# One instruction for a tile's first four groups of one-hots, register loads under the reciprocal, and two small jobs on ScalarE, in a graph and expert layer

## The chip, the core and the metric

The kernel runs on one core of one Trainium2 chip. The metric is the device time of one execution in microseconds. A core has a matrix engine (TensorE, PE in the rows), a vector engine (VectorE, DVE), an engine for activations and scaled copies (ScalarE, ACT), a general engine that also issues indirect DMAs (GpSimd, POOL) and a queue engine that issues plain DMAs (SyncE, SP). Each runs its own program in order; they wait for one another through semaphores.

## The reference

`x` is 6250 nodes by 256 features, `src` and `dst` are 100,000 edges, sorted by `dst`.

```
xn  = layernorm(x)
gnn = segment_sum((xn @ W + b)[src], dst) / max(deg, 1)
mix = linear attention over all nodes, 8 heads, feature map elu+1, then @ wo + bo
x   = x + gnn + mix
h   = layernorm(x)
logits = h @ gate_w + gate_b;  e = argmax;  prb = softmax(logits)[e]
y   = (relu(h @ w1[e] + b1[e]) @ w2[e] + b2[e]) * prb     # 8 experts, capacity 977 rows each
out = x + nan_to_num(y)
```

## The kernel before, in words

Nodes are cut into 49 tiles of 128. After a first part (layernorm of all tiles, a table of normed rows in memory, the attention's key sums) one loop runs over the tiles, and all engines go through it side by side, each with its own `step(t)`.

The graph sum of a tile goes over groups of 512 edges. GpSimd gathers four times 128 rows of a group (L566), VectorE compares the edges' targets with the tile's node numbers and so makes four 128x128 one-hot matrices in one 128x512 instruction (L1291), and TensorE multiplies them with the gathered rows into `pA` and counts degrees in `pD` (L875, L878). The targets are sorted with a density that falls, so tile 0 has some 28 groups, tiles around 15 have four or five, and the last have three or four. Of a tile's groups VectorE makes up to four early (`early`, one tile ahead, in a loop over registers), and the others, `late`, at the start of the tile's own step, as slots of the ring of four come free. `load_ends` (L1304) reads a tile's first, early and last group into registers.

VectorE's step t: late one-hots, degrees of tile t (L1359 to L1365), load of the ends, node numbers moved on by 128 (L1331), early one-hots of tile t+1, sum of the tile's two halves (L1371), output row of tile t-1 (`node_out`, L1397, which waits for `pX` of TensorE), placing of tile t-2's rows among the experts (`place`, L1430 to L1441), a plan for the next expert job (L1448 to L1458), attention shares (L1349 reciprocal, L1351), next queries (L1340), residual of tile t (L1382, releases `tb_ok`), routing of tile t-1 (L1411 to L1420, L1417 releases `nmx_ok`), and the last part of an expert job, `post` (L1469 to L1483).

An expert job is 128 routed rows. The job of number j = t-10 is prepared in step t: rows are loaded (L392), normed on ScalarE (L714), turned, put through the hidden layer on TensorE (L975) and ScalarE (L730), through the second layer (L966) in step t+1, and finished by `post(j)` on VectorE in step t+1. Its output bias `b2` is broadcast into the single buffer `b2r`. SyncE's step t loads, in this order: stores and rows, the next residual tile (L363, after `tb_ok` of VectorE's step t), both halves of the next job's `w1`, 512 KB each (L402), and then the bias of job t-10, 128 KB (L410), once `post` has read the bias before it (`y_sb`). `post(j)` waits for that bias one step later.

ScalarE's step t, in order: `ready` (L680), queries (L692), divisor (L698), `job_rows` (L714), `deviation` (L703), `hidden(t-10)` (L730), `softmax(t-1)` (L708, after `nmx_ok`), `columns(t)` (L722, copies turned tiles out of `pT` and releases `t_sb`). TensorE's step t+1 begins with `project_sum(t)` (L940 to L944 and L953, L954), which waits for `t_sb` and ends in `px_ps`, for which `node_out` of VectorE's step t+1 waits.

Behind the last tile a second, short loop works off the jobs that are left; there ScalarE runs `job_rows`, `hidden`, `columns` per job.

Of the kernel before, what the change touches and what calls it, by code (L numbers as in the profile page):

```python
# [24 lines left out]
G = 4  # L25
# [48 lines left out]
def gps_block(nc, x, src, dst, gnn_w, gnn_b, wq, bq, wk, bk, wv, bv, wo, bo,  # L74
# [8 lines left out]
    with ExitStack() as ctx:  # L83
# [43 lines left out]
        def part_of(n):  # L127
# [53 lines left out]
        dst_t = sb("dst_t", [P, ECP])  # L181
# [12 lines left out]
        ends = sb("ends", [1, 3, NT], I32)  # L194
# [11 lines left out]
        mask = sb("mask", [P, 1])  # L206
        cnt = sb("cnt", [P, 1])
# [11 lines left out]
        sd = sb("sd", [P, 1])  # L219
        tok = sb("tok", [P, 1])  # L220
# [21 lines left out]
          row_stored row_free scat_done plan_ok tail_ok w1a_in w1b_in b2_in j_in j_free xj_ok h0_ps h1_ps h_sb y_ps y_sb  # L242
# [210 lines left out]
        def _(g):  # L453
# [14 lines left out]
            g.memset(empty[:, C_TOK:ROW].bitcast(I32), N).then_inc(S["rows_z"], 1)  # L468
# [132 lines left out]
        def _(a):  # L601
# [115 lines left out]

# [16 lines left out]
            def step(t, turn=True, work=True):  # L734
# [34 lines left out]
            hidden(end)  # L769


        @block.tensor
        def _(pe):
# [85 lines left out]
            pe.sem_inc(S["oh_slots"], OQ)  # L859

            with pe.register("held") as at_r, pe.register("pair") as pair_r, pe.register("now") as now_r, pe.register("last") as last_r:
                pe.reg_mov(at_r, 0)
                pe.reg_mov(pair_r, 1)
# [4 lines left out]
                def add(f, final):  # L868
                    n = pe.snap(pair_r)
                    pe.wait_ge(S["relayed"], f + 1)  # L870
                    pe.sem_inc(S["pe_hold"], 1)
                    pe.wait_ge(S["oh_ready"], n + 1)
# [26 lines left out]
                def sum_some():  # L899

                    now, last = pe.snap(now_r), pe.snap(last_r)
                    with pe.If(now < last):
                        add(now, False)
                        pe.reg_add(now_r, now_r, 1)
                        pe.sem_inc(S["pe_hold"], 1)

                def sum_rest():

                    now, last = pe.snap(now_r), pe.snap(last_r)
                    with pe.If(now < last):  # L910
                        with pe.Fori(now, last) as f:
                            add(f, False)
                        pe.sem_inc(S["pe_hold"], 1)
                    add(last, True)
# [180 lines left out]
        def _(v):  # L1095
# [21 lines left out]
            def edge_limits():  # L1117
# [3 lines left out]
                c(v.tensor_reduce(cmax[:, :], edge_f(0), AX, ALU.max))  # L1121
                c.mark(v.tensor_scalar(wts[0:1, :], iota_row[0:1, 0:NX + 1], -1.0, float(NX + 1), ALU.mult, ALU.add))
# [143 lines left out]
            c(v.tensor_copy(tok[:, :], chunk_id[:, 0:1]))  # L1266
# [11 lines left out]
            K = {"agg_c": 4, "share_c": 1, "x1_c": 2, "tb_c": 1, "route_c": 8, "place_c": 10, "tile_c": 1, "plan_c": 8, "post_c": 6}  # L1278
# [332 lines left out]
```

## Time and profile before

| what | value |
|---|---|
| time, median of 3 (lowest, highest) | 1618.26 us (1616.02, 1620.2) |
| the profiled execution: its time | 1618.89 us |
| its span, first to last instruction | 1617.1 us |
| PE busy | 1176.4 us, 73% |
| DVE busy | 956.2 us, 59% |
| POOL busy | 920.2 us, 57% |
| ACT busy | 508.6 us, 31% |
| mean granted TensorE clock | 0.867 |
| chain that ended last, by engine | DVE 30%, issue 24%, PE 18%, POOL 11%, DVEq 9%, ACT 3% |

The shares are means over stages with different limits, so no row of the table says by itself what a change is worth. "issue" in the chain is time in which an engine waited for nothing that the profile shows; DVEq is register loads and address arithmetic in VectorE's own queue. The loop over tiles runs from the degrees of tile 0, at 282.9 us, to those of tile 48, at 1454.2 us.

### The profile page before, as it was taken

The page shows a single profiled execution, that of the slowest core. Times are in us where ns is not written, and L with a number is a line of the kernel's source. Part 1 is how long each engine was busy: PE and PEld are TensorE (multiplying, and loading weights), DVE is VectorE, ACT ScalarE, POOL GpSimd, SP SyncE. Part 2 cuts the span into 40 slices and gives each one's busy share as a digit, 9 for nine tenths or more (in the row PEclk, how much of TensorE's full clock was granted, in tenths as well). Part 3 has the DMA queues.
Part 4 walks back from the last instruction along what each step waited for, and adds up shares of the span by engine and source line. Part 5 has one row for each costly group of instructions (what it writes and reads, how often), then busy time and mean ns, then how long its engine had stood idle before and what let it go on. Part 6 is the DMA issues. An engine that isn't in the chain of part 4 may idle for free.

```text
span 1617.1 us, 34137 instructions
## 1 busy us (share of the span) xinstructions
PE 1176.4 (73%) x5864; PEld 792.9 (49%) x5865; DVE 956.2 (59%) x3464; ACT 508.6 (31%) x1337; POOL 920.2 (57%) x963
## 2 busy tenths in 40 slices
PE   3777773555565566778788878888888888887885
PEld 2455551222232233555565655555666655566774
DVE  6853331333344464666777777777777777776544
ACT  3822220011112122333334333344344333334331
POOL 4547776677777776777766666564554464201110
PEclk9579997766777787999999999999998898998998
DMA  7493337433333344455455545444444454323452
GB/s 221 160 261 96 103 103 249 145 108 109 106 106 111 111 120 158 146 169 171 147 162 159 158 158 153 147 147 129 154 147 140 139 160 144 114 85 103 137 156 68
DMA packets 141731, 228.88 MB, mean 142 GB/s; under 512 B 29856, under 2 KB 86723, under 8 KB 141618
## 3 DMA queue, kind: packets, MB, share of 16 engines
q0 software_dynamic: 42800, 115.65, 23.6%
q1 hardware_dynamic: 89134, 103.26, 20.8%
q10 hardware_dynamic: 9684, 8.93, 1.8%
q14 instruction: 98, 0.80, 0.2%
q8 instruction: 15, 0.25, 0.1%
HBM read 194.65 MB, written 34.81 MB: 142 GB/s over the span
## 4 chain that ended last, share of the span: by engine, by line
DVE 30%; issue 24%; PE 18%; POOL 11%; DVEq 9%; ACT 3%; DMA 2%; ACTq 2%; POOLq 1%; SPq 0%
POOL shared L566 10%; DVE shared L1349 4%; PE pY L966 4%; PE pH L975 3%; PE pA L875 3%; PE pH L854 3%; DVEq L1304 2%; DVEq L1299 2%; ACTq L673 2%; DMA shared<-table,idx 1%; DVE shared L1480 1%; DVE shared L1469 1%; DVE shared L1478 1%; DVE shared L1483 1%; DVE stats L1401 1%
## 5 line engine op out<-in xcount | busy, mean ns | idle before, releaser
L566 POOL DMA_INDIRECT shared<-table,idx x784 | 770.9, 983 | 317.1 <-issue 255.9
L875 PE MATMUL pA<-shared,onehot 128*128 x976 | 304.4, 419 | 206.0 <-POOLq L546 104.6
L875 PEld LDWEIGHTS pA<-shared,onehot 128*128 x976 | 97.1, 100 | 419.1 <-issue 343.5
L1291 DVE TENSOR_TENSOR onehot<-tile_iota,dst_t 128x512 f32 x244 | 160.7, 693 | 142.5 <-PE pD L878 100.9
L966 PE MATMUL pY<-w2s,shared 128*128 x832 | 194.9, 388 | 21.8 <-ACT shared L730 17.0
L975 PEld LDWEIGHTS pH<-shared 128*128 128x128 f32 x1664 | 193.9, 192 | 2.6
L975 PE MATMUL pH<-shared 128*128 128x128 f32 x1664 | 194.2, 275 | 0.0
L966 PEld LDWEIGHTS pY<-w2s,shared 128*128 128x128 f32 x832 | 157.9, 195 | 44.9 <-issue 24.6
L680 ACT ACTIVATE shared<-pA,rdeg 128x256 f32<-128x256 f32 x49 | 23.2, 473 | 459.7 <-DVE rdeg L1365 447.2
L519 POOL DMA_INDIRECT rows<-rows_sb,row_at x49 | 50.6, 1033 | 199.8 <-issue 199.8
L730 ACT ACTIVATE shared<-pH,b1s 128x128 f32<-128x128 f32 x416 | 116.0, 374 | 122.7 <-PE pH L975 107.8
L1359 DVE CUSTOM_DVE_ANT_1 pD<-pD,ident 128x512 f32<-128x512 f32 x49 | 34.3, 700 | 188.0 <-PE pD L881 151.6
L506 POOL DMA_INDIRECT out_dram<-shared,jtok x52 | 51.6, 992 | 134.1 <-issue 134.1
L878 PE MATMUL pD<-onehot,c 128*128 x244 | 101.5, 416 | 0.0
L940 PE MATMUL pX<-wgs,shared 128*128 128x264 f32 x98 | 48.1, 584 | 62.4 <-ACT shared L722 59.1
L1349 DVE RECIPROCAL shared<-shared 128x256 f32<-128x256 f32 x49 | 85.9, 1753 | 8.4 <-issue 5.8
L921 PE MATMUL pQ<-xts,wqs 128*128 (+1 forms) x392 | 64.2, 314 | 23.7 <-issue 23.7
L692 ACT ACTIVATE shared<-pQ,bqs 128x128 f32<-128x128 f32 x196 | 55.7, 369 | 74.2 <-PE pQ L929 49.0
L708 ACT ACTIVATE lg<-lg,sc 128x8 f32<-128x8 f32 x49 | 14.7, 301 | 198.2 <-DVE sc L1417 198.2
L854 PE MATMUL pH<-shared,w2s 128*128 128x257 f32 (+1 forms) x196 | 53.0, 394 | 26.1 <-DVE w2s L1276 26.1
L944 PE MATMUL pX<-shared 128*128 128x264 f32 x196 | 71.0, 500 | 0.0
L921 PEld LDWEIGHTS pQ<-xts,wqs 128*128 128x128 f32 x392 | 55.7, 219 | 24.2 <-issue 23.9
(270 smaller groups left out, 1788.1 us busy)
## 6 DMA issues: line engine op xcount, KB each, us to landing
shared<-in_L_ffn_w_dram SPq DMA_DIRECT2D x104, 512.0 KB
shared<-table,idx POOLq DMA_INDIRECT x784
w2s<-in_L_ffn_w_dram ACTq DMA_DIRECT2D x8, 1024.0 KB, 16.0
rows<-rows_sb SPq DMA_DIRECT2D x7, 1040.0 KB, 14.1
shared<-rows SPq DMA_DIRECT2D x52, 130.0 KB
shared<-in_L_ffn_b_dram SPq DMA_DIRECT2D x52, 128.0 KB
shared<-in_x_dram SPq DMA_DIRECT2D x12, 512.0 KB, 9.2
table<-w2s SPq DMA_DIRECT2D x12, 512.0 KB, 3.0
```

Of the source, the lines that this page charges most:

```text
L566: g.indirect_dma_start(gathered[:, s * G + j, :], None, table[:, :], bass.IndirectOffsetOnAxis(ap=idx[:, q * G + j:q * G + j + 1], axis=0) ...
L692: ins = a.activation(out_[:, k * P:(k + 1) * P], pQ[:, k * P:(k + 1) * P], f, bias=bqs[:, k:k + 1])
L730: ins = a.activation(hs[:, h * FC // 2 + c, :], ph[:, c * P:(c + 1) * P], ACT.Relu, bias=b1s[:, bass.ds(e * FC + h * FC // 2 + c, 1)])
L854: ins = pe.matmul(gp[k][:, 0:DX], kr[0:rows_n, b, k * P:(k + 1) * P], xall[0:rows_n, t, :], start=False, stop=last)
L875: m = pe.matmul(pA[:, :], onehot[:, n % OQ, j, :], gathered[:, (f % RQ) * G + j, :], start=False, stop=stop)
L878: m = pe.matmul(pD[:, :], ones16, onehot[:, n % OQ, :, :].rearrange("p g n -> p (g n)"), start=False, stop=False)
L921: ins = pe.matmul(pQ[:, m * P:(m + 1) * P], wqs[:, k, m * P:(m + 1) * P], xts[:, bass.ds(t, 1), k, :].rearrange("p t n -> p (t n)"), start ...
L944: ins = pe.matmul(pX[:, 0:GW], qn[:, m * P:(m + 1) * P], ms[:, m, :], start=False, stop=(m == DK - 1))
L966: ins = pe.matmul(pY[:, 0:D], hs[:, c, :], w2s[:, bass.ds(e * FC * D + c * D, D)], start=(c == 0), stop=(c == FC - 1))
L975: ins = pe.matmul((pH0, pH1)[h][:, c * P:(c + 1) * P], w1b[:, h, k, c * P:(c + 1) * P], xjt[:, k * P:(k + 1) * P], start=(k == 0), stop=(k ...
L1291: v.tensor_tensor(onehot[:, n % OQ, :, :], tile_iota[:, :].rearrange("p (a n) -> p a n", a=1).broadcast_to([P, G, P]), dst_t[:, bass.ds(ch ...
L1349: k(v.reciprocal(qn, qn))
```

## The change

Six edits, all on VectorE or moved from it to ScalarE, with what they need on TensorE.

1. `early` becomes one 128x2048 instruction that always makes four groups, also where the tile has fewer. `oh_ready` counts one for it, and TensorE counts a tile's early groups as one and the others singly, with a few more registers and branches (`late_group`, two loops in `sum_rest`).
2. The next tile's ends are loaded two steps ahead between the reciprocal and the multiply in `shares`; `take_ends` moves registers.
3. The job's bias is scaled by the gate probability on ScalarE (`job_bias`, in place), behind `hidden`, and `post` takes product and sum in one instruction; the separate multiply (L1472 of before) goes.
4. The copy of rstd and -mean*rstd into the row (L1415 of before) moves into `softmax` on ScalarE.
5. `place` has two instructions fewer; the token number is kept as a float in the row.
6. `mask`, `cnt` and `sd` become columns of one small tile.

SyncE's program is not changed.

```diff
             def softmax(t):
                 a.wait_ge(S["nmx_ok"], t + 1)
+                a.sem_inc(S["act_hold"], 1)
+                a.activation(rows_sb[:, t % RB, C_RSTD:C_NMR + 1], rn[:, :], ACT.Copy)
                 a.activation(lg[:, 1, :], lg[:, 0, :], ACT.Exp, bias=sc[:, 4:5], accum_out=sc[:, 5:6]).then_inc(S["ex_ok"], 1)
...
+            def job_bias(j):
+                a.wait_ge(S["b2_in"], j * 16 + 16)
+                a.sem_inc(S["act_hold"], 1)
+                a.activation(b2r, b2r, ACT.Copy, scale=jrow[:, j % JB, C_PRB:C_PRB + 1]).then_inc(S["b2_ok"], 1)
...
                 if work:
                     hidden(t - T0)
+                    job_bias(t - T0)
                 if inner or 1 <= t <= NT:
                     softmax(t - 1)
                 columns(t, inner or t < NT, turn)
...
             with a.Fori(0, n - 1) as i:
                 job_rows(i + (J0 + 1))
                 hidden(i + J0)
+                job_bias(i + J0)
                 columns(i + END, False, True)
...
                 def early():
-                    one_hots(v.snap(first_r), v.snap(mid_r), wait=False)
+                    ch = v.snap(first_r)
+                    v.tensor_tensor(onehot[:, :, :, :].rearrange("p q g n -> p (q g) n"),
+                                    tile_iota[:, :].rearrange("p (a n) -> p a n", a=1).broadcast_to([P, EARLY * G, P]),
+                                    dst_t[:, bass.ds(ch % EQ * G, EARLY * G)].rearrange("p (g a) -> p g a", a=1).broadcast_to([P, EARLY * G, P]),
+                                    ALU.is_equal).then_inc(S["oh_ready"], 1)
...
                 def next_tile(t):
-                    load_ends(t + 1)
                     v.wait_ge(S["oh_ready"], v.snap(pair_r))
                     v.sem_inc(S["dve_hold"], 1)
+                    v.reg_add(used_r, used_r, size_r)
+                    take_ends()
...
-                    k(v.reciprocal(qn, qn))
+                    k.mark(v.reciprocal(qn, qn))
+                    if not isinstance(t, int) or t + 2 < NT:
+                        load_ends(t + 2)
+                    k.wait()
...
-                    k.mark(v.tensor_copy(rows_sb[:, t % RB, C_RSTD:C_NMR + 1], rn[:, :]))
...
-                    v.wait_ge(S["b2_in"], j * 16 + 16)
+                    v.wait_ge(S["b2_ok"], j + 1)
                     v.sem_inc(S["dve_hold"], 1)
-                    v.tensor_tensor(y1, pY[:, 0:D], b2r, ALU.add).then_inc(S["y_sb"], 1)
+                    v.scalar_tensor_tensor(y1, pY[:, 0:D], jrow[:, j % JB, C_PRB:C_PRB + 1], b2r, ALU.mult, ALU.add).then_inc(S["y_sb"], 1)
                     v.wait_ge(S["y_sb"], j + 1)
                     v.sem_inc(S["dve_hold"], 1)
-                    k(v.tensor_scalar(y1, y1, jrow[:, j % JB, C_PRB:C_PRB + 1], None, ALU.mult))
...
                 def sum_rest():
-                    now, last = pe.snap(now_r), pe.snap(last_r)
-                    with pe.If(now < last):
-                        with pe.Fori(now, last) as f:
+                    now, mid, last = pe.snap(now_r), pe.snap(mid_r), pe.snap(last_r)
+                    pe.reg_alu(mid_r, mid_r, last_r, ALU.min)
+                    early = pe.snap(mid_r)
+                    with pe.If(now < early):
+                        with pe.Fori(now, early) as f:
                             add(f, False)
                         pe.sem_inc(S["pe_hold"], 1)
+                    pe.reg_alu(now_r, now_r, mid, ALU.max)
+                    late = pe.snap(now_r)
+                    with pe.If(late < last):
+                        with pe.Fori(late, last) as f:
+                            pe.reg_add(pair_r, pair_r, 1)
+                            add(f, False)
+                        pe.sem_inc(S["pe_hold"], 1)
+                    late_group(mid, last)
                     add(last, True)
```

ScalarE, the second half of a step of the loop with a job, from the hidden layer's last activations on, before:

```order
L730 ISA
L730 ACTIVATE shared<-pH,b1s 128x128
L708 ACT_TABLE_LOAD
L708 ACTIVATE lg,sc<-lg,sc 128x8 [waits nmx_ok]
L722 ACTIVATE shared<-pT 128x512 [waits t_ps]
```

And the same place of the changed kernel, whose L736 is the hidden layer, L722 the bias, L707 the copy into the row and L728 the columns:

```order
L736 ACTIVATE shared<-pH,b1s 128x128
L720 ISA
L722 ISA [waits b2_in]
L722 ACTIVATE shared<-shared 128x256
L707 ISA [waits nmx_ok]
L707 ACTIVATE rows_sb<-rn 128x2
L708 ACT_TABLE_LOAD
L708 ACTIVATE lg,sc<-lg,sc 128x8
L728 ACTIVATE shared<-pT 128x512 [waits t_ps]
```

Two instructions now stand between the hidden layer and the table load for Exp, and the first of them waits for the bias.

VectorE, from the reciprocal of the degrees to the sum of the halves, before (L1304 load of the ends, L1331 node numbers, L1299 the loop over early groups):

```order
L1365 RECIPROCAL rdeg<-deg 128x2
L1304 ISA
L1304 TENSOR_LOAD ends
L1331 TENSOR_SCALAR tile_iota<-tile_iota 128x128
L1308 ISA
L1299 UNCONDITIONAL_BRANCH
L1299 ISA
L1291 ISA
L1291 TENSOR_TENSOR onehot<-tile_iota,dst_t 128x512
L1295 ISA
L1299 COMPARE_AND_BRANCH
L1371 SCALAR_TENSOR_TENSOR shared<-pA,rdeg,shared 128x256
```

And after, where L1375 is the node numbers and L1347 the one instruction:

```order
L1412 RECIPROCAL rdeg<-deg 128x2
L1372 ISA
L1375 TENSOR_SCALAR tile_iota<-tile_iota 128x128
L1346 ISA
L1347 TENSOR_TENSOR onehot<-tile_iota,dst_t 128x2048
L1351 REGISTER_ALU
L1418 SCALAR_TENSOR_TENSOR shared<-pA,rdeg,shared 128x256
```

The load and the loop's branches are gone from here; the load now stands behind the 128x256 reciprocal.

## Rows read from the trace of the kernel before

**Rows 1.** Busy time by stretch: window, PE, PEld, DVE, ACT, POOL busy, clock, DMA.

```profile
500.00:700.00 200.00, 134.49 (x624) 77.48 (x622) 109.11 (x394) 52.60 (x124) 146.55 (x153) 0.82 0.45 134
...
900.00:1100.00 200.00, 168.17 (x947) 121.88 (x947) 146.07 (x543) 78.62 (x198) 119.09 (x123) 0.95 0.49 150
```

**Rows 2.** The gathers in the page's groups: busy, mean ns of one, idle before.

```profile
L566 POOL DMA_INDIRECT shared<-table,idx x784 | 770.9, 983 | 317.1 <-issue 255.9
```

**Rows 3.** Timeline of VectorE, step 28: start us, us, instruction, idle before.

```profile
1031.10 0.23 DVE L1331 TENSOR_SCALAR tile_iota<-tile_iota 128x128 f32<-128x128 f32 x1 [0.96 <-issue]
1031.82 2.54 DVE L1291 TENSOR_TENSOR onehot<-tile_iota,dst_t 128x512 f32 x4 [0.49 <-DVE tile_iota L1331]
...
1034.74 0.42 DVE L1397 TENSOR_TENSOR rows_sb<-pX,shared 128x256 f32 x1
...
1042.94 0.48 DVE L1382 SCALAR_TENSOR_TENSOR shared<-shared,mask 128x256 f32<-128x256 f32 x1
...
1045.55 0.42 DVE L1469 TENSOR_TENSOR shared<-pY,shared 128x256 f32<-128x256 f32 x1 [0.18 <-issue]
1046.29 0.35 DVE L1472 TENSOR_SCALAR shared<-shared 128x256 f32<-128x256 f32 x1 [0.32 <-DVE shared L1469]
...
1050.52 0.70 DVE L1359 CUSTOM_DVE_ANT_1 pD<-pD,ident 128x512 f32<-128x512 f32 x1 [1.09 <-issue]
```

**Rows 4.** Timeline of SyncE's DMA issues in the same step.

```profile
1045.02 1.05 SPq L402 DMA_DIRECT2D shared<-in_L_ffn_w_dram  x2
1047.03 0.36 SPq L410 DMA_DIRECT2D shared<-in_L_ffn_b_dram  x1
```

**Rows 5.** Timeline of ScalarE, same step, behind the hidden layer.

```profile
1039.29 1.28 ACT L708 ACT_TABLE_LOAD   x1
1044.80 0.30 ACT L708 ACTIVATE lg<-lg,sc 128x8 f32<-128x8 f32 x1 [4.23 <-DVE sc L1417]
...
1045.10 0.58 ACT L722 ACTIVATE shared<-pT 128x512 f32<-128x512 f32 x1
```

**Rows 6.** Timeline of TensorE: the projection's first matmuls in steps 29 and 30.

```profile
1046.11 0.71 PE L940 MATMUL pX<-wgs,shared 128*128 128x264 f32 x2 [1.31 <-ACT shared L722]
...
1067.17 1.24 PE L940 MATMUL pX<-wgs,shared 128*128 128x264 f32 x2 [3.31 <-ACT shared L722]
```

**Rows 7.** Stretches of both projections, first to last matmul, columns as in rows 1.

```profile
1046.10:1048.60 2.50, 2.49 (x14) 1.74 (x15) 1.95 (x6) 0.00 (x0) 1.89 (x3) 1.00 0.93 274
...
1067.10:1071.70 4.60, 4.53 (x14) 2.83 (x14) 2.73 (x9) 0.00 (x0) 3.38 (x5) 0.50 0.94 250
```

**Rows 8.** Timeline of VectorE, degrees of tiles 10, 18 and 48.

```profile
622.18 0.70 DVE L1359 CUSTOM_DVE_ANT_1 pD<-pD,ident 128x512 f32<-128x512 f32 x1 [14.51 <-PE pD L881]
...
811.98 0.70 DVE L1359 CUSTOM_DVE_ANT_1 pD<-pD,ident 128x512 f32<-128x512 f32 x1 [1.09 <-issue]
...
1454.22 0.70 DVE L1359 CUSTOM_DVE_ANT_1 pD<-pD,ident 128x512 f32<-128x512 f32 x1 [0.76 <-DVE shared L1483]
```

**Rows 9.** Timeline of SyncE in the loop of jobs behind the tiles.

```profile
1505.42 2.16 SPq L402 DMA_DIRECT2D shared<-in_L_ffn_w_dram  x2
1508.56 0.36 SPq L410 DMA_DIRECT2D shared<-in_L_ffn_b_dram  x1
...
1586.68 2.14 SPq L402 DMA_DIRECT2D shared<-in_L_ffn_w_dram  x2
```

**Rows 10.** Timeline of VectorE there: the sum with the bias.

```profile
1512.76 0.42 DVE L1469 TENSOR_TENSOR shared<-pY,shared 128x256 f32<-128x256 f32 x1 [3.01 <-DMA shared<-in_L_ffn_b_dram]
```

**Rows 11.** Timeline of TensorE there: the next job's hidden layer begins.

```profile
1512.24 0.94 PE L975 MATMUL pH<-shared 128*128 128x128 f32 x7
```

**Rows 12.** Groups of instructions, ScalarE: a scaled copy of 128x256.

```profile
L680 ACT ACTIVATE shared<-pA,rdeg 128x256 f32<-128x256 f32 x49 | 23.2, 473 | 459.7 <-DVE rdeg L1365 447.2 <-issue 12.5
```

**Rows 13.** Timeline of ScalarE at 1479 us: a table load and what follows it.

```profile
1479.87 1.28 ACT L708 ACT_TABLE_LOAD   x1
1481.17 0.30 ACT L708 ACTIVATE lg<-lg,sc 128x8 f32<-128x8 f32 x1
```

More of the change, by code:

```diff
@@ L193, in gps_block @@
         planw = sb("planw", [1, PB * 2], I32)
-        ends = sb("ends", [1, 3, NT], I32)
+        ends = sb("ends", [1, 3, NT + 1], I32)
         idx = sb("idx", [P, IDX], I32)
@@ L218, in gps_block @@
         rn = sb("rn", [P, 2])
-        sd = sb("sd", [P, 1])
-        tok = sb("tok", [P, 1])
+        small = sb("small", [P, 8])
+        mask, cnt, sd = (small[:, i:i + 1] for i in range(3))
         wts = sb("wts", [1, NX + 1])
@@ L769, in _ @@
             hidden(end)
+            job_bias(end)
         @block.tensor
@@ L858, in _ @@
             pe.sem_inc(S["slots"], FIRST)
-            pe.sem_inc(S["oh_slots"], OQ)
-            with pe.register("held") as at_r, pe.register("pair") as pair_r, pe.register("now") as now_r, pe.register("last") as last_r:
+            with pe.register("held") as at_r, pe.register("pair") as pair_r, pe.register("now") as now_r, pe.register("lo") as lo_r, pe.register("mid") as mid_r, pe.register("last") as last_r:
                 pe.reg_mov(at_r, 0)
-                pe.reg_mov(pair_r, 1)
+                pe.reg_mov(pair_r, 0)
+                pe.reg_mov(lo_r, 0)
                 def load_span(t):
@@ L899, in sum_some @@
                 def sum_some():
[L901 removed]
+                    now, mid, last = pe.snap(now_r), pe.snap(mid_r), pe.snap(last_r)
                     with pe.If(now < last):
+                        late_group(mid, now)
                         add(now, False)
@@ L1265, in _ @@
             c.mark(v.tensor_copy(tile_iota[:, :], iota_row[:, :]))
-            c(v.tensor_copy(tok[:, :], chunk_id[:, 0:1]))
+            c.wait()
             def keys(t, b):
@@ L1276, in features, with one_hot @@
                 v.scalar_tensor_tensor(kr[:, b, :], kb[:, b, :], 1.0, kr[:, b, :], ALU.min, ALU.add).then_inc(S["kk_ok"], 1)
-            K = {"agg_c": 4, "share_c": 1, "x1_c": 2, "tb_c": 1, "route_c": 8, "place_c": 10, "tile_c": 1, "plan_c": 8, "post_c": 6}
+            K = {"agg_c": 4, "share_c": 1, "x1_c": 2, "tb_c": 1, "route_c": 7, "place_c": 8, "tile_c": 1, "plan_c": 8, "post_c": 5}
             def part(name, t):
                 return Chain(v, S[name], t * K[name])
-            with v.register("pair_v") as pair_r, v.register("first") as first_r, v.register("early_end") as mid_r, v.register("end") as end_r:
-                v.reg_mov(pair_r, 1)
-                def one_hot(ch, wait=True):
-                    n = v.snap(pair_r)
-                    if wait:
-                        v.wait_ge(S["oh_slots"], n)
-                    v.tensor_tensor(onehot[:, n % OQ, :, :],
+            with v.register("pair_v") as pair_r, v.register("first") as first_r, v.register("early_end") as mid_r, v.register("end") as end_r, v.register("first_n") as first_n, v.register("early_n") as mid_n, v.register("size") as size_r, v.register("size_n") as size_n, v.register("used") as used_r, v.register("need") as need_r:
+                v.reg_mov(pair_r, 0)
+                v.reg_mov(used_r, 0)
+                def one_hot(ch):
+                    g = v.snap(ch - v.snap(first_r))
+                    v.wait_ge(S["oh_slots"], v.snap(need_r))
+                    v.reg_add(need_r, need_r, 1)
+                    v.tensor_tensor(onehot[:, g % OQ, :, :],
                                     tile_iota[:, :].rearrange("p (a n) -> p a n", a=1).broadcast_to([P, G, P]),
```

58 lines of the change are left out of this document (35 added, 23 removed).

## The prediction, made before the changed kernel ran

> **What bounds the kernel now.** I began with the busy time by stretch, because shares over the whole span mix stages. Up to 700 us GpSimd is full: 146.6 us busy in 153 instructions of 200 us, and before a gather it is idle 317.1/784 = 0.40 us in the mean, so that 146.6 + 61 fills the stretch, while 900 to 1100 is not full (119.1 + 49 = 168) [rows 1, 2]. In between, VectorE's wait before a tile's degrees goes from 14.51 us for `pD` at tile 10 to 1.09 us of its own issue at tile 18 [rows 8]: so the gathers set the pace until about tile 18. From there the timeline of VectorE is the view to read: in step 28 it has no idle stretch over 1.1 us, and before the next tile's degrees stands 1.09 us of its own issue and no wait for TensorE [rows 3]. VectorE's own program is the bound of tiles 18 to 48: 1454.22 - 811.98 = 642.2 us for 30 steps, 21.4 each [rows 8]. Behind the tiles the loop of jobs has the period (1586.68 - 1505.42)/9 = 9.03 us [rows 9], set by TensorE and the hidden layer between.
>
> **What VectorE saves.** Per step with four early groups: the load of the ends, most of the 0.96 us before L1331, so about 0.7. The four one-hots take 2.54 us now; 128x256 takes 0.42 (L1397) and four of 128x512 in a row 2.54, or 0.62 to 0.64 apiece, so 0.2 us in each instruction doesn't grow with its size, and one of 2048 should take some 2.3; with a shorter start (0.49 now) 0.4 us less. Tiles with three groups now pay 1.9 and will pay 2.3, so they lose 0.2 net. The copy L1415 gives 0.2, `place` 0.2, and the multiply in `post` the 0.74 us from L1469 to L1472, less 0.05 for the wider operation [rows 3]. That is 2.2 us in a step with four groups, 1.6 with three, about 1.9 in the mean, and 30 x 1.9 = 57 us if VectorE stayed the bound. Before tile 18 it gives nothing, since the gathers are the cover. The load of the ends runs beside a reciprocal of over 1.5 us; if the two don't overlap it costs up to 0.8 a step. TensorE's added registers and branches I bound by 0 and 0.8 us a step; they come while it waits for gathers before tile 18, and later it waits for ScalarE (1.31 and 3.31 us) [rows 6], so I take nothing.
>
> **What ScalarE is made to wait for.** `job_bias(t-10)` stands in ScalarE's step t between `hidden` and `softmax(t-1)`, and waits for the bias of that same job. SyncE issues it last in its step t: after the next residual tile, which waits for the end of L1382 (1043.42), and after the two halves of `w1` (1045.02), at 1047.03, so 3.6 us behind VectorE's residual [rows 3, 4]. Until now it was wanted one step later, by `post`, and had 16 us to spare. What it takes to land shows where it is waited for, in the loop of jobs: issued at 1508.56, used at 1512.76, 4.2 us, with 1 MB of weights issued ahead of it [rows 9, 10]. In the loop over tiles the gathers share the DMA, so I take 4.7 and keep 4.2 and 5.2 as ends. So the bias of step 28 is there at 1051.7, while Exp, which is now behind it in the queue, began at 1044.80 [rows 5]: 7 us late. Queued behind it are `softmax(t-1)` and `columns(t)`, and for `t_sb` of `columns` TensorE's whole next step waits, whose projection gives `px_ps`, for which VectorE's `node_out` waits. That closes a ring of one step, from L1397 to the L1397 of the next step:
>
> 1. L1397 to the end of L1382, 1043.42 - 1034.74 = 8.7, less 0.2 for the shorter `place`: 8.5 [rows 3].
> 2. To the issue of the bias, 3.6 [rows 3, 4].
> 3. Landing, 4.7.
> 4. ScalarE: bias scaled 0.47, as the scaled copy L680 of the same size [rows 12]; the copy into the row 0.3, as the small Exp; then the table load for Exp. It took its 1.28 us at 1039.29, beside the wait for VectorE; now the bias and the copy stand ahead of it in the order, so it starts only behind both waits, 1.28; Exp to columns 0.30; columns 0.58 [rows 5]. Together 2.9.
> 5. L722's end (1045.68) to L940 (1046.11), 0.4 [rows 5, 6].
> 6. The projection, first to last matmul: 2.5 us at granted clock 1.00 (2.4 GHz), 4.6 at 0.50 (1.2 GHz) [rows 7]. It was at the upper level behind 1.31 us of idle TensorE and at the lower behind 3.31 [rows 6]. TensorE's step has some 18 to 21 us of work (1046.11 to 1067.17 less 3.31 idle is 17.8 with three groups), so in a ring of 25 us it idles about 4 us before each projection. I take 4.6.
>
> Sum 8.5 + 3.6 + 4.7 + 2.9 + 0.4 + 4.6 = 24.7 us a step. VectorE has 19.5 us of work for it, so its savings lie wholly beside the wait, except the 0.2 of point 1.
>
> Over the kernel: tiles 18 to 48, 30 x (24.7 - 21.4) = 99. Steps 10 to 17 take 811.98 - 622.18 = 189.8 us now, at the gathers' pace, and would take 8 x 24.7 = 198 [rows 8]: 8. The two or three steps behind tile 48 are of the same kind, 2 x 3.3 = 7. In the loop of jobs the bias stands before `columns(j)`, for which the hidden layer of job j+1 waits: it lands at 1512.76, scaling 0.47, half-width columns 0.4, and 0.4 to TensorE give 1514.0 instead of 1512.24 [rows 10, 11]: 1.8 us a job, 9 jobs, 16. Sum 130. On the profiled execution's 1618.9 that is 1749; its own time is 0.6 us over the median, which changes nothing. I say 1748.
>
> **A rule weighed.** At 1479.87 a table load follows directly on the hidden layer, and Exp starts 1.30 us after it, so a switch costs 1.3 us on ScalarE here [rows 13]. The Trainium skill, "ScalarE: Activation LUTs", section "What ACT_TABLE_LOAD costs", puts the load at about 1283 ns, which the trace has, and adds a drain of about 1380 ns at each switch, which these rows don't show. By the page the ring is about 1.4 us longer.
>
> **The rivals.** (a) The ring holds, but TensorE stays at the upper clock: for it speaks that its idle is less in steps with four groups, against it the 3.31 us row. The ring is then 22.6, and the sum 30 x 1.2 + 0 + 2 + 16 = 54, so 1673. (b) A switch of tables costs more when it stands between two dependent activations than the 1.3 us of rows 13, by as much again: 41 x 1.3 = 53 more, 1801. (c) The bias is no bound and VectorE stays it: 1619 - 57 = 1562. It decides at the point where the bias lands before `nmx_ok`, 1044.8 in step 28; that would need SyncE to issue it 7 us earlier, and nothing in its order does. That is the side of a gain. (d) TensorE's own ring over two steps: projection start to the end of a four-group sum some 21 us, degrees to L1397 5, then 8.5 + 3.6 + 4.7 + 2.9 + 0.4: 46 for two steps, 23 each. It is shorter than 24.7, but would hold the time near 1685 if the one-step ring were shorter than I think. (e) The early one-hots as one instruction don't pay in the tiles with three groups; in the forecast they lie beside the wait and move nothing, so the time is the same.
>
> A lone DMA could be quicker than 4.7. The Trainium skill, "DMA: Bandwidth & Descriptors", section "Anatomy of one DMA", gives a fixed cost of about 2.0 us and the rest by size. By it a bias of 128 KB that didn't stand behind the weights would make the ring about 2.4 us shorter, an estimate; the 4.2 us of rows 9 and 10 stand against it.
>
> **How the numbers follow.** The ring at the lower clock 0.62; (a) and (d) together, or a mixture of clocks, 0.21; (b) 0.08; (c) 0.05; something that I don't see, half of it near no change and half on either side, 0.04. The forecast's own range, from a landing of 4.2 to 5.2, no cost to 0.8 us for the load of the ends, and half of the jobs at the lower clock, is 1725 to 1785. For 8 in 10 I go down to case (a) and not as far as (b): 1672 to 1790. A difference under 0.3%, 5 us, can't be told from none here. Faster 0.06, same 0.01, slower 0.93.
>
> **What would show it.** In the changed kernel's trace, from tile 18 on: degrees 24 to 25.5 us apart; the bias's activation on ScalarE idle for some 10 us before it with the DMA of the bias as releaser; the table load right behind the copy into the row, none of it hidden; TensorE idle about 4 us before L940's successor, clock near 0.5 in the projection; VectorE idle 4 to 6 us before `node_out` with pX as releaser. The one 128x2048 instruction near 2.3 us; the load of the ends within the reciprocal. In the loop of jobs, a period of 10.8 us. The forecast is wrong if the bias is waited for on ScalarE for less than 3 us, or if VectorE has no idle time before `node_out`.

## The result, and the profile after

The changed kernel takes 1786.02 us (median of 8 runs, 1777.45 to 1790.08), against 1617.01 us for the kernel before in runs beside it (8, 1614.41 to 1620.20). The ratio is 1.1035 with a 95% interval of 1.1011 to 1.1058: slower. The profiled execution has a span of 1782.8 us, 165.7 more than the one before.

On the page of the changed kernel, the groups of instructions (line, engine, operation, tiles, count | busy, mean ns | idle before, releaser) name the new wait, and DMA now is 9% of the chain that ended last:

```profile
PE 32%; issue 23%; POOL 12%; DVE 12%; DMA 9%; ACT 4%; SPq 4%; DVEq 2%; POOLq 1%; ACTq 1%
L722 ACT ACTIVATE shared<-shared 128x256 f32<-128x256 f32 x52 | 26.4, 508 | 337.0 <-DMA shared<-in_L_ffn_b_dram 337.0
L1347 DVE TENSOR_TENSOR onehot<-tile_iota,dst_t 128x2048 f16<-128x2048 f32 x49 | 112.6, 2298 | 16.3 <-DVE tile_iota L1375 9.7
L564 POOL DMA_INDIRECT shared<-table,idx x784 | 817.6, 1043 | 359.6 <-issue 258.5
```

L722 is `job_bias`: ScalarE stands 337 us waiting for a bias. To see what that costs, the span is cut at VectorE's degrees (L1359 before [rows 8], L1406 now; the timeline, with start, duration, instruction and idle before it). These are tiles 0, 10, 18 and 48 of the changed kernel:

```profile
297.53 0.70 DVE L1406 CUSTOM_DVE_ANT_1 pD<-pD,ident 128x512 f32<-128x512 f32 x1 [0.70 <-issue]
642.93 0.70 DVE L1406 CUSTOM_DVE_ANT_1 pD<-pD,ident 128x512 f32<-128x512 f32 x1 [14.83 <-PE pD L890]
...
843.95 0.70 DVE L1406 CUSTOM_DVE_ANT_1 pD<-pD,ident 128x512 f32<-128x512 f32 x1 [4.24 <-PE pD L890]
...
1584.15 0.70 DVE L1406 CUSTOM_DVE_ANT_1 pD<-pD,ident 128x512 f32<-128x512 f32 x1 [1.48 <-PE pD L890]
```

With tile 0 of the kernel before at 282.87, the 165.7 us split so. The same cuts serve for all kernels below (us of one profiled execution each; that of k8_best is 4.6 us above the median of its runs, the others lie within 4 us of theirs):

| kernel | to tile 0 | 0 to 10 | 10 to 18 | 18 to 48 (a step) | behind 48 | span |
|---|---|---|---|---|---|---|
| before | 282.9 | 339.3 | 189.8 | 642.2 (21.4) | 162.9 | 1617.1 |
| after | 297.5 | 345.4 | 201.0 | 740.2 (24.7) | 198.6 | 1782.8 |
| k3_bias_alone | 282.2 | 340.8 | 197.4 | 745.7 (24.9) | 198.6 | 1764.6 |
| k2_no_bias | 296.9 | 347.1 | 184.1 | 611.1 (20.4) | 160.7 | 1599.9 |
| k1_bias_last | 296.6 | 345.3 | 181.1 | 606.3 (20.2) | 163.6 | 1592.9 |
| k4_table_first | 296.1 | 347.0 | 190.8 | 701.6 (23.4) | 193.0 | 1728.5 |
| k5_bias_dma_first | 296.0 | 346.3 | 187.8 | 689.6 (23.0) | 172.8 | 1692.4 |
| k6_pe_count | 289.1 | 345.6 | 196.7 | 743.3 (24.8) | 197.4 | 1772.1 |
| k8_best | 291.3 | 346.5 | 181.7 | 602.3 (20.1) | 161.8 | 1583.6 |
| k9_four_onehots | 291.9 | 336.4 | 178.0 | 603.3 (20.1) | 163.8 | 1573.4 |
| k10_two_onehots | 290.2 | 336.7 | 179.1 | 596.5 (19.9) | 163.6 | 1566.1 |

The ring of one step can be followed in the changed kernel's timeline, here step 29, engine after engine. VectorE, from `node_out` to the residual, and then its wait before the degrees:

```profile
1097.32 0.43 DVE L1444 TENSOR_TENSOR rows_sb<-pX,shared 128x256 f32 x1 [1.90 <-PE pX L981]
...
1102.53 1.75 DVE L1393 RECIPROCAL shared<-shared 128x256 f32<-128x256 f32 x1
1104.32 0.42 DVE L1398 TENSOR_TENSOR shared<-shared 128x256 f32<-128x256 f32 x1
...
1105.48 0.48 DVE L1429 SCALAR_TENSOR_TENSOR shared<-shared,small 128x256 f32<-128x256 f32 x1
...
1114.88 0.70 DVE L1406 CUSTOM_DVE_ANT_1 pD<-pD,ident 128x512 f32<-128x512 f32 x1 [3.45 <-PE pD L890]
```

SyncE's queue:

```profile
1106.22 0.35 SPq L361 DMA_DIRECT2D shared<-in_x_dram  x1
1107.57 1.05 SPq L400 DMA_DIRECT2D shared<-in_L_ffn_w_dram  x2
1109.57 0.36 SPq L408 DMA_DIRECT2D shared<-in_L_ffn_b_dram  x1
```

ScalarE, which has the bias 4.82 us after its issue, and the table load right behind the copy into the row:

```profile
1114.39 0.51 ACT L722 ACTIVATE shared<-shared 128x256 f32<-128x256 f32 x1 [7.65 <-DMA shared<-in_L_ffn_b_dram]
1114.81 0.19 ACT L707 ACTIVATE rows_sb<-rn 128x2 f32 x1
1115.00 1.28 ACT L708 ACT_TABLE_LOAD   x1
1116.30 0.30 ACT L708 ACTIVATE lg<-lg,sc 128x8 f32<-128x8 f32 x1
1116.50 0.19 ACT L708 ACTIVATION_READ_ACCUMULATOR lg<-lg,sc 128x1 f32 x1
1116.60 0.57 ACT L728 ACTIVATE shared<-pT 128x512 f32<-128x512 f32 x1
```

TensorE, first and last instruction of the projection:

```profile
1117.60 1.24 PE L967 MATMUL pX<-wgs,shared 128*128 128x264 f32 x2 [2.95 <-ACT shared L728]
...
1122.03 0.17 PE L981 MATMUL pX<-cnt,c 128*128 128x8 f16 x1
```

and over just that stretch the busy times by engine, then granted clock, DMA share and GB/s:

```profile
1117.60:1122.20 4.60, 4.60 (x14) 2.89 (x15) 2.06 (x2) 0.00 (x0) 3.99 (x3) 0.50 0.19 54
```

So the ring of this step (the chain of waits from one `node_out`, L1444, to the next) is 8.64 (L1444 to the end of L1429, 1105.96) + 3.61 (to L408) + 4.82 (landing) + 2.78 (to the end of L728, 1117.17) + 0.43 + 4.6 = 24.9, and 0.3 more until `node_out` starts, at 1122.51. The clock was at its lower level, after 2.95 us in which TensorE was idle.

### The profile page after: what moved, and what is told of

It is laid out like the page before. It is cut to its first block, busy times and chain, and to the rows that moved or that the text cites. A ratio compares the mean times of both kernels' runs of the same rounds, so it can differ in the third digit from the quotient of the medians.

```text
span 1782.8 us, 33755 instructions
## 1 busy us (share of the span) xinstructions
PE 1234.4 (69%) x5864; PEld 819.3 (46%) x5865; DVE 929.1 (52%) x3137; ACT 543.3 (30%) x1438; POOL 967.9 (54%) x963
## 4 chain that ended last, share of the span: by engine, by line
PE 32%; issue 23%; POOL 12%; DVE 12%; DMA 9%; ACT 4%; SPq 4%; DVEq 2%; POOLq 1%; ACTq 1%
POOL shared L564 12%; DMA shared<-in_L_ffn_b_dram 8%; PE pA L884 6%; PE pH L1002 5%; PE pX L971 3%; PE pY L993 3%; PE pH L863 3%; PE pX L967 2%; PE pX L969 2%; DVE shared L1393 2%; SPq L295 2%; SPq L400 1%; PE pQ L948 1%; ACT shared L728 1%; PE pD L887 1%
## 5 line engine op out<-in xcount | busy, mean ns | idle before, releaser
L564 POOL DMA_INDIRECT shared<-table,idx x784 | 817.6, 1043 | 359.6 <-issue 258.5
L884 PE MATMUL pA<-shared,onehot 128*128 x976 | 312.8, 426 | 241.4 <-POOLq L544 122.1
L1002 PE MATMUL pH<-shared 128*128 128x128 f32 x1664 | 198.4, 278 | 15.6 <-ACT shared L728 15.6
L1002 PEld LDWEIGHTS pH<-shared 128*128 128x128 f32 x1664 | 196.3, 195 | 21.6 <-issue 19.5
L1406 DVE CUSTOM_DVE_ANT_1 pD<-pD,ident 128x512 f32<-128x512 f32 x49 | 34.3, 700 | 268.7 <-PE pD L890 268.0
L736 ACT ACTIVATE shared<-pH,b1s 128x128 f32<-128x128 f32 x416 | 118.5, 368 | 137.6 <-PE pH L1002 135.8
L967 PE MATMUL pX<-wgs,shared 128*128 128x264 f32 x98 | 55.6, 667 | 124.3 <-ACT shared L728 120.4
L722 ACT ACTIVATE shared<-shared 128x256 f32<-128x256 f32 x52 | 26.4, 508 | 337.0 <-DMA shared<-in_L_ffn_b_dram 337.0
L1347 DVE TENSOR_TENSOR onehot<-tile_iota,dst_t 128x2048 f16<-128x2048 f32 x49 | 112.6, 2298 | 16.3 <-DVE tile_iota L1375 9.7
L1321 DVE TENSOR_TENSOR onehot<-tile_iota,dst_t 128x512 f32 x65 | 45.2, 695 | 135.3 <-PE pD L887 123.1
L1393 DVE RECIPROCAL shared<-shared 128x256 f32<-128x256 f32 x49 | 85.9, 1753 | 8.8 <-issue 6.1
L948 PE MATMUL pQ<-xts,wqs 128*128 (+1 forms) x392 | 71.3, 338 | 22.8 <-issue 22.8
L967 PEld LDWEIGHTS pX<-wgs,shared 128*128 128x128 f32 x98 | 22.7, 287 | 139.4 <-issue 139.4
L971 PE MATMUL pX<-shared 128*128 128x264 f32 x196 | 86.0, 587 | 0.0
```

Source lines behind the costliest of these rows:

```text
L564: g.indirect_dma_start(gathered[:, s * G + j, :], None, table[:, :], bass.IndirectOffsetOnAxis(ap=idx[:, q * G + j:q * G + j + 1], axis=0) ...
L736: ins = a.activation(hs[:, h * FC // 2 + c, :], ph[:, c * P:(c + 1) * P], ACT.Relu, bias=b1s[:, bass.ds(e * FC + h * FC // 2 + c, 1)])
L884: m = pe.matmul(pA[:, :], onehot[:, n % OQ, j, :], gathered[:, (f % RQ) * G + j, :], start=False, stop=stop)
L948: ins = pe.matmul(pQ[:, m * P:(m + 1) * P], wqs[:, k, m * P:(m + 1) * P], xts[:, bass.ds(t, 1), k, :].rearrange("p t n -> p (t n)"), start ...
L967: pe.matmul(pX[:, 0:GW], st[:, 0:P], wgs[:, 0, :], start=True, stop=False)
L971: ins = pe.matmul(pX[:, 0:GW], qn[:, m * P:(m + 1) * P], ms[:, m, :], start=False, stop=(m == DK - 1))
```

## The experiments

**The bias, taken out and alone.** `k2_no_bias` is the changed kernel in which `post` waits for the bias and multiplies on VectorE as before; `k3_bias_alone` is the kernel before with the third edit alone: `job_bias` on ScalarE, and product and sum in one instruction in `post`.

```diff
 k2
-                    job_bias(t - T0)
+                    k(v.tensor_scalar(y1, y1, jrow[:, j % JB, C_PRB:C_PRB + 1], None, ALU.mult))
 k3, on the kernel before
+                    job_bias(t - T0)
```

Expected of k2: 

> The changed kernel with the bias and the multiply of the gate probability done on VectorE as before; the other edits stay. Theory A: as with the bias scaled last, but VectorE has its multiply of 0.7 us a step back: about 1580 + 30 x 0.7 = 1601 us. Theory B: above 1740 us.

Expected of k3: 

> The kernel before with only the scaling of the bias moved to ScalarE. Theory A: the whole ring of 24 to 25 us a step from tile 10 on and 10.8 us a job, but none of the loss before tile 10: 1786 - 21 = about 1765 us, a little less since the copy into the row isn't there. Theory B: within 20 us of 1617 us.

Measured: k2 1603.27 us, ratio 0.9919 (0.9903 to 0.9936); k3 1763.27, ratio 1.0900 (1.0880 to 1.0919). On k3's page ScalarE's wait is the same to the tenth of a microsecond:

```profile
L722 ACT ACTIVATE shared<-shared 128x256 f32<-128x256 f32 x52 | 26.4, 508 | 337.0 <-DMA shared<-in_L_ffn_b_dram 337.0
```

The bias alone is the whole slowdown from tile 18 on and in the loop of jobs: k3 takes as long there as the changed kernel. The other edits give 31 us in tiles 18 to 48 when nothing hides them (k2 against before), but cost 14 us ahead of tile 0 and 8 in tiles 0 to 10.

**The same wait, last in the queue.** `k1_bias_last` keeps the scaling on ScalarE and moves it behind `columns`, in both loops.

```diff
-                    job_bias(t - T0)
                 ...
                 columns(t, inner or t < NT, turn)
+                if work:
+                    job_bias(t - T0)
```

> The changed kernel with the scaling of the bias moved behind the columns on ScalarE, in the loop over tiles and in the loop of jobs; nothing else differs. Theory A (the bias's wait on ScalarE closes a ring of one step): ScalarE still waits for the bias, but the columns are out before, so the ring is gone. VectorE bounds the tiles again at some 19.5 us a step from tile 18 on, the loop of jobs is back at 9.0 us a job, and what stays is the loss of about 21 us before tile 10. Time 1617 + 21 - 57 = about 1580 us. Theory B (the loss comes from the one wide one-hot instruction, TensorE's extra branches or the table load that is no longer hidden): the time stays above 1740 us.

Measured: 1595.68 us, ratio 0.9893 (0.9855 to 0.9931). It came 16 us above what was expected, because tiles 18 to 48 take 20.2 us a step and not 19.5: VectorE's wait before the degrees is 1.48 us there in the mean, against 1.09 before, nearly all of it up to tile 31, where it is for `pD` of TensorE. That is 0.4 of the 0.7; the rest stays open. The early costs were in the expectation. What matters is the group of `job_bias` on the page:

```profile
L722 ACT ACTIVATE shared<-shared 128x256 f32<-128x256 f32 x52 | 26.4, 508 | 231.5 <-DMA shared<-in_L_ffn_b_dram 231.5
```

ScalarE still waits 231.5 us for the bias, and the kernel is 1.1% faster than before. Not the length of the wait cost the time, but what was queued behind it.

**The terms of the ring.** If the ring is what the forecast says, each term taken out must come off every step. `k4_table_first` issues a scratch Exp ahead of the wait, which brings the table load there. `k5_bias_dma_first` lets SyncE issue the bias ahead of the next weights.

```diff
 k4
+                        a.activation(small[:, 5:6], eps[:, 0:1], ACT.Exp)
                     job_bias(t - T0)
 k5
+                    load_bias(t - T0, bias == "first")
                     load_weights(t - T0 + 1, weights == "first")
-                    load_bias(t - T0, bias == "first")
```

> The changed kernel with an Exp of one column into an unused column ahead of the bias, so that the table load stands beside the wait for the bias and not behind it. Theory A1 (ring of one step): each of some 40 steps is shorter by the 1.28 us of the table load, less 0.1 for the extra instruction: 1786 - 45 = about 1740 us. Theory A2 (what decides is TensorE's ring over two steps, in which ScalarE's part counts once in two steps): half of that, about 1762 us. Theory B: no change.

Measured: 1732.49 us, ratio 1.0721 (1.0701 to 1.0742), 53.5 under the changed kernel. ScalarE's timeline in k4:

```profile
1081.96 1.28 ACT L756 ACT_TABLE_LOAD   x1
1083.26 0.20 ACT L756 ACTIVATE small<-eps 128x1 f32<-128x1 f32 x1
1091.26 0.51 ACT L722 ACTIVATE shared<-shared 128x256 f32<-128x256 f32 x1 [7.80 <-DMA shared<-in_L_ffn_b_dram]
1091.67 0.19 ACT L707 ACTIVATE rows_sb<-rn 128x2 f32 x1
1091.76 0.28 ACT L708 ACTIVATE lg<-lg,sc 128x8 f32<-128x8 f32 x1
1091.96 0.19 ACT L708 ACTIVATION_READ_ACCUMULATOR lg<-lg,sc 128x1 f32 x1
1092.05 0.57 ACT L728 ACTIVATE shared<-pT 128x512 f32<-128x512 f32 x1
```

From L722 to L728 it is 0.79 us, against 2.21 in the changed kernel, and tiles 18 to 48 became 38.6 us shorter, 1.29 a step. That number by itself does not part a ring of one step from one of two (rival d), since shorter steps also changed the clock; the means below do.

> The changed kernel with SyncE issuing a job's bias ahead of the next job's two weight halves and not behind them, in both loops. Theory A with the landing time set by the megabyte ahead of the bias: the bias is still issued about 3.5 us behind the residual, since it then waits for the post part to have read the bias before it, but lands in 2 to 2.5 us and not 4.8; the ring is 2.5 us shorter in 38 steps, and the loop of jobs is back near 9 us a job: 1786 - 95 - 16 = about 1675 us. Rival (the landing time doesn't come from the weights): the same 1786 us.

Measured: 1694.10 us, ratio 1.0477 (1.0461 to 1.0493). SyncE's queue in k5, and ScalarE's wait in the same step:

```profile
1096.94 0.35 SPq L361 DMA_DIRECT2D shared<-in_x_dram  x1
1099.46 0.35 SPq L408 DMA_DIRECT2D shared<-in_L_ffn_b_dram  x1
1100.94 1.04 SPq L400 DMA_DIRECT2D shared<-in_L_ffn_w_dram  x2
```

```profile
1103.25 0.51 ACT L722 ACTIVATE shared<-shared 128x256 f32<-128x256 f32 x1 [5.86 <-DMA shared<-in_L_ffn_b_dram]
```

The bias is issued 2.5 us behind L361 instead of 3.35, and is used 3.8 us later instead of 4.8. That is 1.8 us a step by these rows; the steps of tiles 18 to 48 became 1.7 shorter. The expectation took a shorter landing still and came out 19 us too low.

The ring can be cut in every step of tiles 18 to 46, at the same instructions as in step 29. The means over these 29 steps, in us:

| kernel | `node_out` to end of residual | to issue of the bias | to its use | ScalarE | to TensorE | projection | to `node_out` | sum |
|---|---|---|---|---|---|---|---|---|
| after | 8.66 | 3.56 | 4.72 | 2.78 | 0.43 | 4.29 | 0.32 | 24.76 |
| k4_table_first | 8.65 | 3.60 | 4.80 | 1.37 | 0.46 | 3.82 | 0.63 | 23.32 |
| k5_bias_dma_first | 8.65 | 2.73 | 3.87 | 2.78 | 0.46 | 3.84 | 0.66 | 22.99 |

In the changed kernel VectorE waited for the projection before `node_out` in all 29 steps, and the hand-overs between the engines take the same time in each of them, so the ring of one step was the bound and no other wait ended last. In k4 ScalarE's part is shorter by 1.41 us and the projection by 0.47, since it runs at a higher clock in some steps; k5 is alike, with 0.83 and 0.85 off the issue and the landing. But in nine of the 29 steps of either kernel VectorE comes to `node_out` without a wait. There the ring is no longer the bound, so what these two gained is a mixture.

**TensorE's counting.** Ahead of tile 0 nothing waits for a bias, and yet 14.7 us were lost. In `k6_pe_count` the wide instruction raises `oh_ready` by `EARLY`, and TensorE counts one for each group, without the two loops and the branches for late groups.

```diff
-                                    ALU.is_equal).then_inc(S["oh_ready"], 1)
+                                    ALU.is_equal).then_inc(S["oh_ready"], EARLY)
                 ...
-                    late_group(mid, last)
```

> The changed kernel with the early instruction raising its semaphore by four, so that TensorE counts groups singly in one loop and has no branch for late groups; ScalarE's part is as changed. Theory C (the 15 us lost before the first tile's degrees are TensorE's branch before each of some 28 groups in the sweep over the keys): tile 0's degrees are back at about 283 us and the time falls by 15 to 20 us to about 1768. Rival D (VectorE's own registers in front of each one-hot, or the wide instruction, lose it): tile 0's degrees stay at about 297 us and the time within 5 us of 1786.

Measured: 1771.78 us, ratio 1.0948 (1.0931 to 1.0965). Tile 0's degrees:

```profile
289.13 0.70 DVE L1394 CUSTOM_DVE_ANT_1 pD<-pD,ident 128x512 f32<-128x512 f32 x1 [0.71 <-issue]
```

297.5 without the edit, 289.1 with it, 282.9 before: in this pair 8.4 of the 14.7 us. The table allows a better estimate. The five kernels with the branches reach tile 0's degrees at 296.0 to 297.5, the four without them at 289.1 to 291.9, and the two with neither the branches nor the other edits ahead of it at 282.2 and 282.9. So TensorE's branches and the register work that went with them cost about 6 us, and some 8 remain. Over the whole span TensorE idled for its own issue before the group matmuls 111.5 us in the changed kernel, 82.4 in k6 and 75.2 in the kernel before.

Theory C wanted all of the loss, D none; neither holds alone. The rest stays open: some register work for the table of ends and the rounds of the ring remains in k6 on both engines, and no run here separates it. It isn't the width of the early one-hots, for k9 is at 291.9.

**A better kernel, and the width of the one-hots.** `k8_best` joins k1 and k6, and moves the copy into the row behind Exp, so that the table load no longer stands behind a wait. `k9_four_onehots` and `k10_two_onehots` are k8 with the early groups as four instructions of 128x512, and as two of 128x1024.

```diff
 k8
-                a.activation(rows_sb[:, t % RB, C_RSTD:C_NMR + 1], rn[:, :], ACT.Copy)
                 a.activation(lg[:, 1, :], lg[:, 0, :], ACT.Exp, bias=sc[:, 4:5], accum_out=sc[:, 5:6])
+                a.activation(rows_sb[:, t % RB, C_RSTD:C_NMR + 1], rn[:, :], ACT.Copy).then_inc(S["ex_ok"], 1)
 k10
+                    for q in range(0, EARLY, 2):
+                        v.tensor_tensor(onehot[:, q:q + 2, :, :].rearrange("p q g n -> p (q g) n"),
 k9
+                    for q in range(EARLY):
+                        v.tensor_tensor(onehot[:, q, :, :],
```

> The kernel with the bias scaled behind the columns, and besides TensorE's counting without a branch and the copy into the row behind Exp, so that the table load is ahead of the wait again. If theories A and C hold: 1596 us less 15 to 20 us before tile 10, less some 0.9 us in each of 14 steps in which VectorE still waited for the group sums: about 1566 us. If C fails: about 1585 us.

> The kernel of k8_best with the early groups made by four 128x512 instructions, unrolled and without registers between, in place of one 128x2048. Measures what the wide instruction alone is worth: 2.54 us in place of 2.29, so 0.25 us in each of some 30 steps that VectorE bounds, 7 us slower than k8_best. Rival: no difference, because the loop's registers and branches were the cost and not the instruction's start.

> The kernel of k8_best with the early groups made by two 128x1024 instructions, between one 128x2048 (k8_best, 1580.8 us) and four 128x512 (k9_four_onehots, 1575.1 us). Theory E (a GpSimd DMA issue that meets a VectorE instruction is held until that ends, so the longest gather issue follows the longest one-hot): the longest gather issue is about 2.0 us, between 3.06 and 1.49, the mean between 1.054 and 0.983 us, tiles 0 to 10 take about 339 us, a step that VectorE bounds 19.8 us: about 1574 us. Rival (the wide instruction costs only since the first group's one-hots are ready later): gather issues as in k8_best and a time near 1581 us.

Measured: k8 1580.79 us, ratio 0.9777 (0.9756 to 0.9799); k9 1575.11, ratio 0.9750 (0.9736 to 0.9764); k10 **1566.25, ratio 0.9680 (0.9667 to 0.9693)**, the best of all, 51 us under the kernel before. k8 missed its 1566: the edit of TensorE's counting gives 6 us and not 15 to 20, and the wide one-hot costs time of its own, as follows. k9 was expected to be slower than k8 by what VectorE pays for three more instructions, and was 5.7 us faster, with ranges that overlap (1574.4 to 1579.5 and 1577.0 to 1586.8). The table is the stronger evidence: tiles 0 to 10, at the pace of the gathers [rows 1, 2], take 345.3 to 347.1 us in all seven kernels with the 128x2048 instruction, and 336.4 to 340.8 in the four without it. GpSimd's gathers in the changed kernel, beside VectorE's wide one-hot (1116.98 to 1119.27):

```profile
1115.78 0.94 POOL L564 DMA_INDIRECT shared<-table,idx  x1 [0.30 <-issue]
1117.03 3.06 POOL L564 DMA_INDIRECT shared<-table,idx  x1 [0.31 <-issue]
1120.39 0.95 POOL L564 DMA_INDIRECT shared<-table,idx  x1 [0.30 <-issue]
```

The one that started within the one-hot ended 0.82 us behind it (1120.09). Over all 784 gathers, the view of that one line (duration min/median/max in ns) says how that goes with the width. k8, one instruction of 128x2048:

```profile
L564 POOL DMA_INDIRECT shared<-table,idx x784: 940/947/3064, 91.6 to 1365.5; - x196
```

k10, two of 128x1024:

```profile
L564 POOL DMA_INDIRECT shared<-table,idx x784: 940/946/2021, 91.7 to 1346.1; - x196
```

k9, four of 128x512:

```profile
L564 POOL DMA_INDIRECT shared<-table,idx x784: 940/946/1492, 91.5 to 1352.4; - x196
```

The longest is 0.94 us and nearly one whole one-hot (their means on the pages are 2.29, 1.22 and 0.69 us), while the median doesn't move. Between the degrees of tiles 0 and 10 the gathers keep GpSimd busy 10.4 us longer in k8 than in k9, where 10.1 us were lost (window, its length, busy time in gathers, their number, granted clock, DMA share, GB/s; k8, then k9):

```profile
291.33:637.78 346.45, 247.43 (x244) 0.71 0.38 113
```

```profile
291.87:628.27 336.40, 237.00 (x243) 0.71 0.39 115
```

Is it any long instruction of VectorE, or this kind? The traces tell. In k8, 42 gathers start within the wide comparison; all end behind it and take 2.50 us in the mean. 38 start within the reciprocal of 1.75 us, which reads one tensor, and the longest of them takes 0.99. A pair from the changed kernel:

```profile
1127.77 1.75 DVE L1393 RECIPROCAL shared<-shared 128x256 f32<-128x256 f32 x1 [0.20 <-issue]
1127.89 0.95 POOL L564 DMA_INDIRECT shared<-table,idx  x1 [0.30 <-issue]
```

k10 has the pace of k9 in tiles 0 to 10, and 6.8 us less than it in tiles 18 to 48, 0.23 a step, where VectorE is the bound.

## Why the prediction was right, and where it was short

1. *The mechanism.* Named before the run, it was there in each row: 337 us of ScalarE waiting for the bias, the table load right behind the copy, VectorE waiting for pX L981, the projection of step 29 at granted clock 0.50. The idle times were smaller than announced: 7.1 us in the mean on ScalarE for "some 10", 3.2 on TensorE for "about 4", 2.9 on VectorE before `node_out` for "4 to 6", where another part of VectorE's idle time stands before the degrees (3.45 us in step 29). k1 shows that it was the place of the wait, k2 and k3 that it was this edit alone.
2. *The size of the ring.* 24.7 us a step forecast, 24.7 measured over thirty steps; 99 us for tiles 18 to 48, 98 measured. The terms of step 29 against the forecast's: 8.64 for 8.5, 3.61 for 3.6, 4.82 for 4.7, 2.78 for 2.9, 0.43 for 0.4, 4.6 for 4.6. That the sum agrees to a tenth is in part luck. Over 29 steps the projection took 4.29 us and not 4.6, since the clock was between its two levels in some, and the forecast had no term for the 0.32 from the projection's end to `node_out`; the two cancel.
3. *Rivals.* (a) The upper clock falls: of the 30 projections of tiles 18 to 48, 26 ran at a granted clock under 0.6 and none at 1.00, where the kernel before had 13 and 13. (b) A dearer switch of tables falls: Exp starts 1.30 us after the table load began, behind the copy as in [rows 13]. The drain that the Trainium skill, "ScalarE: Activation LUTs", section "What ACT_TABLE_LOAD costs", adds is not seen here either; k4 took 1.4 us out of ScalarE's part of a step and not 2.7. (c) The gain falls with L722's wait, (d) with the 29 steps of the changed kernel whose one-step ring closes with VectorE waiting in each. (e) took the wide one-hot as without effect on the time; it had one, by way of the gathers (point 5).
4. *The step that failed: "TensorE's added registers and branches I bound by 0 and 0.8 us a step [...] so I take nothing".* The cover that was named, its wait for gathers, is not there ahead of tile 0. The edits cost 14.7 us up to there, about 6 of them by TensorE's branches and registers (k6 and the table); the rest is not explained.
5. *"Before tile 18 it gives nothing, since the gathers are the cover".* For VectorE's time that was so, but the wide one-hot makes the gathers themselves longer (mean 1043 ns, before 983 [rows 2]). Tiles 0 to 10 took 6.1 us more, and k9 and k10, which take the width back, lose nothing there.
6. *Behind tile 48, and steps 10 to 17.* The terms were 7 + 16 and 8 us; measured 35.7 and 11.2. The last nine jobs show in SyncE's issues of the next weights, in the changed kernel the first, two in the middle and the last:

```profile
1650.17 2.16 SPq L400 DMA_DIRECT2D shared<-in_L_ffn_w_dram  x2
1660.82 2.15 SPq L400 DMA_DIRECT2D shared<-in_L_ffn_w_dram  x2
1673.76 2.23 SPq L400 DMA_DIRECT2D shared<-in_L_ffn_w_dram  x2
...
1749.03 2.14 SPq L400 DMA_DIRECT2D shared<-in_L_ffn_w_dram  x2
```

   These nine jobs take 98.9 us against 81.3 [rows 9], 17.6 more where 16 was forecast. Eight of them take 10.6 to 10.9 (forecast 10.8) and one 12.9, in which the granted clock fell to 0.69 in the mean of the hidden layer, so that its 32 matmuls took 5.46 us and not 3.83 as at 1.00:

```profile
1669.90 5.46 PE L1002 MATMUL pH<-shared 128*128 128x128 f32 x32 [2.10 <-ACT shared L728]
...
1692.91 3.83 PE L1002 MATMUL pH<-shared 128*128 128x128 f32 x32 [1.42 <-ACT shared L728]
```

   In k5, with the bias issued first, nine jobs take 81.2 again, so the 1.8 us a job came from the bias's place behind the weights. The error lies in what surrounds them: from tile 48's degrees to the first of these issues 66.0 us against 51.2 (1505.42 [rows 9] less 1454.22 [rows 8]), 14.8 more where I took 7 for two or three steps, and 3.4 behind the last issue, where I had no term. Of the 14.8, 6.7 stand between tile 48's degrees and the next `node_out`, before and after:

```profile
1456.83 0.42 DVE L1397 TENSOR_TENSOR rows_sb<-pX,shared 128x256 f32<-128x256 f32 x1
```

```profile
1593.49 0.42 DVE L1444 TENSOR_TENSOR rows_sb<-pX,shared 128x256 f32<-128x256 f32 x1 [4.02 <-PE pX L981]
```

   That is 2.6 us behind the degrees before and 9.3 now: the projection of this step too had waited for a bias, and the forecast's cut at the degrees left that part out. The other 8.1 are close to the 7. The 3.4 at the very end stay open.
7. *The smaller ones.* The wide one-hot takes 2.30 us, forecast 2.3; but the working gives less. If 0.2 us of each instruction is its start, one in place of four saves 0.6 of the 2.54, which is 1.9. By k9 (four in a row, 123.5/49 = 2.52) three starts fewer save 0.23. The load of the ends is hidden: 1.79 us from the reciprocal L1393 to L1398. VectorE's saving of 1.9 us a step was too large: k1, whose VectorE has the changed kernel's program, gains 1.2 (20.2 against 21.4), and the best kernel, k10, 1.5.

Points 4 to 6 together are 14.7 + 6.1 + 3.2 + 12.7 = 36.7 us, and tiles 18 to 48 came 1.0 below their term. That is the 35.7 by which the spans' difference, 165.7, exceeds the forecast's 130; the rest of the 38 from 1748 to 1786 is mostly the distance of the profiled executions from the medians. All these errors lie on one side. The result stands 1 us above the range that the forecast gave for its own mechanism, 1725 to 1785, and inside the wider one.

## What to carry to other kernels

Before an instruction that waits for a DMA goes into an in-order queue, ask what stands behind it and whether that feeds the next step. The same 0.5 us of work cost 147 us ahead of `softmax` and `columns` (k3), and behind them it left a gain (k1 is 7.6 us faster than k2); and a table load follows its activation behind the wait, unless something that needs the table comes first. When an edit is costed at nothing, name the cover for every stretch of the program, its beginning too. An instruction that merges four saves its own engine a little, and can hold another engine for its whole length; two of half the width were the best here.

## What the runs showed of the hardware

- A gather on GpSimd that starts within a VectorE comparison of two tensors ends only behind it: at most 3.06, 2.02 and 1.49 us for one-hots of 2.29, 1.22 and 0.69 us, with a median of 0.95 in all three. It held for all 42 such gathers in k8 and all 66 in k10; in the changed kernel 39 of 43, and the four others had started within the comparison's first 0.04 us. A reciprocal of 1.75 us with one tensor read holds none (38 gathers in k8, at most 0.99 us). The Trainium skill, "SBUF — State Buffer", section "SBUF: two separate sides", says that such a VectorE instruction and one of GpSimd that reads SBUF share a port pair which one of them holds for its whole length. These rows agree.
- 128 KB of bias were used 3.87 us after SyncE's issue with the next weights behind it (k5, mean of 29 steps, 3.2 to 5.3), and 4.72 with 1 MB of weights ahead (the changed kernel, 3.9 to 6.1). The Trainium skill, "DMA: Bandwidth & Descriptors", section "Anatomy of one DMA — SWDGE (gpsimd) path", has a fixed cost of 2.0 us, from which the prediction estimated 2.4 us less; 0.85 was there. The page's fit is for DMAs that GpSimd issues, and this one is SyncE's, so the two are not the same case.
- Branches and register work in TensorE's own queue cost time where nothing else covers them: without them (k6) TensorE idled 82.4 us for its own issue before the group matmuls instead of 111.5, and tile 0's degrees came about 6 us earlier.
- The projection of the same matmuls took 2.53 us at granted clock 1.00 (13 of the 30 in tiles 18 to 48 of the kernel before) and 4.59 at 0.50 (10 of them); the other seven lie between in both.
